# Attention maxima from 32-row strips on the plain keys, with a third query buffer and a new list order

### What does this kernel compute?

```python
xn = x * rsqrt(mean(x * x) + EPS) * norm_w
q = (xn @ w_q) * rf        # 16 heads of 8
k = (xn @ w_k) * rf        # 4 key heads of 8
scores = einsum('brknd,bkmd->brknm', q5, k) / scale
scores = where(causal, scores, -inf)
s = einsum('brknm,bkmd->brknd', softmax(scores), v)
x = x + s @ w_o
...   # then a routed feed-forward of 8 experts, a gated scan layer, a channel mixer
```

### What was edited?

The masked keys KZ and their writes are gone. A stage of the maxima now makes, for two heads, four products of 32 rows: two blocks of 128 queries with 256 keys each, each head into a PSUM bank of its own, and takes two banks of the ring. VectorE reduces one head's bank per step, 128 columns and 256 columns. The shifted scores read KS directly; the row of ones that KZ carried is added as KS is written. QS has three buffers instead of two, and KS two instead of one. The schedule adds 0.12 us when TensorE goes from one form of product to another, its grain is 0.3 instead of 0.1, HELD has new figures and FIRST is replaced.

```diff
-    "spm": ("PE", 0.52, None), "spe": ("ACT", 0.5, None), "kzp": ("POOL", 1.04, None), "kza": ("ACT", 1, None),
-    "vm": ("PE", 0.83, None), "va": ("ACT", 0.18, None), "mxm": ("PE", 0.25, None), "mxr": ("DVE", 0.74, None),
+    "spm": ("PE", 0.52, None), "spe": ("ACT", 0.5, None),
+    "vm": ("PE", 0.83, None), "va": ("ACT", 0.18, None), "mxm": ("PE", 0.26, None), "mxr": ("DVE", 0.56, None),
...
-    "atm": ("PE", 0.45, None), "ate": ("ACT", 0.92, "exp"), "causal": ("POOL", 0.72, None),
-    "pv": ("PE", 0.75, None), "ot": ("ACT", 0.5, None), "nrt": ("PE", 0.45, None), "nrd": ("DVE", 0.5, None),
+    "atm": ("PE", 0.26, None), "ate": ("ACT", 0.92, "exp"), "causal": ("POOL", 0.72, None),
+    "pv": ("PE", 0.66, None), "ot": ("ACT", 0.5, None), "nrt": ("PE", 0.45, None), "nrd": ("DVE", 0.5, None),
...
-HOP, SWITCH, GRAIN = 0.08, 1.3, 0.1
+FORM, TURNED = {"mxm": "rows", "atm": "rows", "pv": "columns"}, 0.12
+HOP, SWITCH, GRAIN = 0.08, 1.3, 0.3
...
-            switch = SWITCH if wants and table != wants else 0.0
+            switch = SWITCH if wants and table != wants else TURNED if engine == "PE" and form != FORM.get(stage) else 0.0
...
     def maxima(b, g):
-        for u in range(3):
-            yield stage("mxm", b, g, u, takes=[(RR, "mx", (b, g, u), ("mx_red", b, g, u))],
-                        after=[("kzp", b), ("kza", b), ("spe", b // 2, g)] + ([("mh", b - 2)] if b > 1 else []))
-            yield stage("mxr", b, g, u)
+        for u in range(2):
+            yield stage("mxm", b, g, u, takes=[(RR, "mx", (b, g, 2 * u + n), ("mx_red", b, g, 2 * u + n)) for n in range(2)],
+                        after=[("spe", b // 2, 4), ("spe", b // 2, g)] + ([("mh", b - 2)] if b > 1 else []))
+            for n in range(2):
+                yield stage("mxr", b, g, 2 * u + n)
...
-    QS = [sb(f"QS{k}", [128, 4, CH], R, where=part) for k in range(2)]
+    QS = [sb(f"QS{k}", [128, 4, CH], R, where=part) for k in range(3)]
...
-    KZ = [sb(f"KZ{k}", [128, 4, S], R, where=part) for k in range(2)]
-    KS = sb("KS", [128, CH], R, where=part)
+    KS = [sb(f"KS{k}", [128, CH], R, where=part) for k in range(2)]
...
         def mxm(b, g, u):
...
-            pe.matmul(bk.rearrange("p (j n) -> p j n", n=wd), q, ks, start=True, stop=True).then_inc(sems["mx_mm"], 1)
+            for blk in range(2):
+                for j in (2 * u, 2 * u + 1):
+                    r = slice(32 * j, 32 * j + 32)
+                    q = QS[c % 3][r, g, n0 + 128 * blk:n0 + 128 * blk + 128]
+                    m = pe.matmul(bank("mx", b, g, j)[:, S * blk:S * blk + S], q, KS[c % 2][r, n0:n0 + S], start=True, stop=True)
+            m.then_inc(sems["mx_mm"], 1)
...
-            for j in range(CH // wd):
-                s = slice(wd * j, wd * j + wd)
-                m = dve.tensor_tensor_reduce(JK[n % 2][:, s], bk[:, s], CM[:, 256 - wd:256] if wd == 128 else CM[:, 0:256], -1.0, 3.0e38,
-                                             ALU.add, ALU.min, o[:, j:j + 1])
+            for blk, s in enumerate((slice(0, 128), slice(S, 2 * S))):
+                m = dve.tensor_tensor_reduce(JK[n % 2][:, s], bk[:, s], CM[:, 0:256] if blk else CM[:, 128:256], -1.0, 3.0e38,
+                                             ALU.add, ALU.min, mt[:, blk, g, j:j + 1])
...
+                act.activation(KS[c % 2][:, :], bank("sp", c, g), ACT.Identity, bias=col(C_ON)).then_inc(sems["qs"], 1)
```

More of the change, by code:

```diff
@@ L28 @@
 N1 = C1 * (2 * CH // TR) - E + 1
-C_ID, C_MEAN, C_CEN, C_RF, C_L, C_BM, C_ON, C_EPS = 0, 128, 256, 384, 640, 704, 708, 712
-NCONST = 716
+C_ID, C_MEAN, C_CEN, C_RF, C_L, C_ON, C_EPS = 0, 128, 256, 384, 640, 704, 708
+NCONST = 712
 S_UT, S_KE, S_TH = 0, 128, 136
@@ L51, in constants @@
             c[32 * j + 8 * k:32 * j + 8 * k + 8, C_RF:C_RF + S] = rf.T
-        c[32 * j:32 * j + 32, C_BM + j] = 1.0
-        c[32 * j + 24:32 * j + 26, C_ON + j] = 1.0
+        c[32 * j + 24:32 * j + 26, C_ON] = 1.0
     c[:, C_L:C_L + 64] = (np.arange(8)[None, :] < np.arange(8)[:, None]).reshape(1, 64)
@@ L102 @@
 FIRST = {
[L103 to L112, removed]
+    **dict.fromkeys(("pjm", "pjt", "pjh", "pjl",), -29.0),
+    **dict.fromkeys(("spm", "spe",), -13.0),
+    **dict.fromkeys(("vm", "va",), -81.0),
+    **dict.fromkeys(("mxm", "mxr",), 119.0),
+    **dict.fromkeys(("mh", "qmt", "qma",), 5.0),
+    **dict.fromkeys(("atm", "ate", "causal",), -41.0),
+    **dict.fromkeys(("pv", "ot",), -5.0),
+    **dict.fromkeys(("nrt", "nrd",), -21.0),
+    **dict.fromkeys(("rtm", "rtl", "rt_sig", "rt_cmp", "rt_tie", "rt_rank", "rt_sum", "rt_out",), -64.0),
+    **dict.fromkeys(("htt", "hta",), 30.0),
+    **dict.fromkeys(("lc", "ln_sq", "ln_var", "ln_rs", "ln_norm", "ln_mod",), 79.0),
+    **dict.fromkeys(("rms_sq", "rms_var", "rms_rs", "rms_norm",), 43.0),
+    **dict.fromkeys(("plan_tiles", "plan_bias", "plan_rows",), -42.0),
+    **dict.fromkeys(("gelu",), 22.0),
+    **dict.fromkeys(("down", "ev",), 29.0),
+    **dict.fromkeys(("tw",), 11.0),
+    **dict.fromkeys(("load_late",), 26.0)
 }
@@ L144, in take, with frees @@
         return k, prior
-    def free(self, done):
+    def frees(self, done):
         at = []
@@ L152, in free @@
                 at.append((max(ends, default=0.0), n, k))
-        return (min(at)[2], min(at)[0]) if at else (None, None)
+        return sorted(at)
+    def free(self, done):
+        at = self.frees(done)
+        return (at[0][2], at[0][0]) if at else (None, None)
 class Plan:
@@ L204, in arrange @@
 def arrange(P, jobs, done, grain, first, banks=(), more={}):
-    free, table, live = {}, None, []
+    free, table, form, live = {}, None, None, []
     jobs = [(ready, list(job)) for ready, job in jobs]
@@ L225, in arrange @@
             for n, (ring, *_) in enumerate(takes):
-                k, when = ring.free(done)
-                if k is None or sum(r is ring for r, *_ in takes) > 1 and n and len(ring.ids) < 2:
+                nth = sum(r is ring for r, *_ in takes[:n])
+                if len(ring.frees(done)) <= nth:
                     gone = True
                     break
-                start = max(start, when + HOP)
+                start = max(start, ring.frees(done)[nth][0] + HOP)
             if gone:
                 continue
-            switch = SWITCH if wants and table != wants else 0.0
+            switch = SWITCH if wants and table != wants else TURNED if engine == "PE" and form != FORM.get(stage) else 0.0
             score = (round((start + switch) / grain), -tail[(stage, *key)])
@@ L250, in arrange @@
         table = wants or table
+        if engine == "PE":
+            form = FORM.get(stage)
         x[2] = end + HOP
@@ L263 @@
     "wq": "wq", "pj_mm": "pjm", "pj_tt": "pjt", "hi": "pjh", "lo": "pjl", "sp_mm": "spm", "qs": "spe", "v_mm": "vm", "va": "va",
-    "kz_p": "kzp", "kz_a": "kza", "mx_mm": "mxm", "mx_red": "mxr", "mh": "mh", "qm_tp": "qmt", "qm": "qma",
+    "mx_mm": "mxm", "mx_red": "mxr", "mh": "mh", "qm_tp": "qmt", "qm": "qma",
     "at_mm": "atm", "at_exp": "ate", "causal": "causal", "pv": "pv", "ot": "ot", "ot_tp": "nrt", "sn": "nrd", "st_tp": "stt", "st": "sta",
@@ L332, in copies @@
     def copies(c, g):
-        busy = [] if c < 2 or g == 4 else [("mxm", 2 * c - 3, g, u) for u in range(3)] + [("qma", 2 * c - 3, g // 2)]
-        if g == 4 and c:
-            busy = [("kzp", 2 * c - 1), ("kza", 2 * c - 1)]
+        busy = [] if c < 3 or g == 4 else [x for b in (2 * c - 6, 2 * c - 5) for x in (("mxm", b, g, 0), ("mxm", b, g, 1), ("qma", b, g // 2))]
+        if g == 4 and c > 1:
+            busy = [("atm", b, u) for b in (2 * c - 4, 2 * c - 3) for u in range(6)]
         yield stage("spm", c, g, takes=[(RR, "sp", (c, g), ("qs", c, g))],
@@ L343, in values @@
         yield stage("va", c)
-    def keys(b, name):
-        yield stage(name, b, after=[("spe", b // 2, 4)] + ([("atm", b - 2, u) for u in range(6)] if b > 1 else []))
     def maxima(b, g):
-        for u in range(3):
-            yield stage("mxm", b, g, u, takes=[(RR, "mx", (b, g, u), ("mx_red", b, g, u))],
-                        after=[("kzp", b), ("kza", b), ("spe", b // 2, g)] + ([("mh", b - 2)] if b > 1 else []))
-            yield stage("mxr", b, g, u)
+        for u in range(2):
[3 more added lines that the diff above has]
+                yield stage("mxr", b, g, 2 * u + n)
     def highest(b):
-        yield stage("mh", b, after=[("mxr", b, g, 2) for g in range(4)] + ([("qmt", b - 1, h) for h in range(2)] if b else []))
+        yield stage("mh", b, after=[("mxr", b, g, 3) for g in range(4)] + ([("qmt", b - 1, h) for h in range(2)] if b else []))
     def shifted(b, h):
@@ L443, in turn_weights @@
         for n in range(6):
-            yield stage("tw", n, takes=[(RR, "tw", (n,), ("tw_hi", n))], after=[("up", "s", NS - 1, 3)])
+            yield stage("tw", n, takes=[(RR, "tw", (n,), ("tw_hi", n))], after=[("up", "s", NS - 1, 3), ("load_late",)])
     def shared_units(ring, cs, after=()):
@@ L456, in shared_units @@
```

(46 more changed lines are left out.)

### What did one profiled run look like?

How to read it: one execution, slowest core, us unless ns; L and a number is a source line. 1 busy time by engine, 2 the same in 40 slices (tenths; PEclk the granted TensorE clock), 3 DMA queues, 4 the chain that set the end, 5 groups by cost and what they waited for, 6 DMA issues and landing times.

```text
span 845.6 us, 12452 instructions
## 1 busy us (share of the span) xinstructions
PE 767.1 (91%) x3726; PEld 467.5 (55%) x3726; DVE 483.8 (57%) x1862; ACT 485.2 (57%) x741; POOL 365.4 (43%) x540
## 2 busy tenths in 40 slices
PE   5989999999898788988999999996988899999995
PEld 4444354444454454555988899984654544444432
DVE  3398987679874768854353222212335479665472
ACT  2758665776567435546534555541656778862464
POOL 6336544454339557572541111135437373230273
PEclk9999998999999967989999999997989999999998
DMA  9990000000001000014875567611001010000003
GB/s 292 381 321 1 2 1 0 2 2 1 1 1 33 19 26 26 7 32 149 258 217 152 170 209 211 186 41 40 26 25 43 15 38 8 0 1 0 0 13 88
DMA packets 59711, 64.18 MB, mean 76 GB/s; under 512 B 6330, under 2 KB 42524, under 8 KB 59644
## 3 DMA queue, kind: packets, MB, share of 16 engines
q1 hardware_dynamic: 53266, 49.84, 18.9%
q0 software_dynamic: 6320, 13.53, 5.2%
q10 hardware_dynamic: 58, 0.02, 0.0%
HBM read 35.18 MB, written 28.18 MB: 75 GB/s over the span
## 4 chain that ended last, share of the span: by engine, by line
PE 63%; DVE 11%; issue 8%; ACT 7%; POOL 6%; another core or an unknown queue 2%; DMA 1%; POOLq 0%; SPq 0%; DVEq 0%; ACTq 0%
PE PS L1045 11%; PE PS L1034 8%; DVE JK L1237 5%; PE PS L908 4%; PE PS L1108 3%; PE PS L1115 3%; PE PS L946 3%; PE PS L1101 3%; PE PS L851 3%; POOL expert_rows L1863 3%; PE PS L857 2%; PE PS L863 2%; PE PS L1031 2%; PE PS L931 2%
## 5 line engine op out<-in xcount | busy, mean ns | idle before, releaser
L1237 DVE CUSTOM_DVE_ANT_0 JK<-PS,CM 128x256 bf16<-128x256 f32 (+1 forms) x512 | 147.8, 353 | 24.6 <-PE PS L908 22.6
L1717 ACT ACTIVATE GF<-PS,XN 128x256 f32<-128x256 f32 x156 | 73.8, 474 | 77.3 <-PE PS L1034 71.0
L908 PE MATMUL PS<-KZ,QS 128*128 128x512 f32 x192 | 90.1, 514 | 11.0 <-DVE MX L1237 6.4
L1045 PEld LDWEIGHTS PS<-WD,GF 128*128 128x128 f32 x624 | 91.2, 193 | 10.3 <-ACT GF L1717 2.5
L1045 PE MATMUL PS<-WD,GF 128*128 128x128 f32 x624 | 95.8, 277 | 1.1 <-ACT GF L1717 1.1
L1034 PE MATMUL PS<-XS,WU 128*128 128x256 f32 x312 | 94.6, 386 | 1.0 <-DVE XS L1461 0.6
L1817 POOL TENSOR_SCALAR H<-xc,MOD 128x256 f32<-128x256 f32 x56 | 33.3, 605 | 139.6 <-DVE xc L1206 139.5
L1671 ACT ACTIVATE PA<-PS 128x1024 f32<-128x1024 f32 x64 | 64.3, 1024 | 39.4 <-PE PS L931 38.1
L1854 POOL TENSOR_SCALAR_AFFINE_SELECT PA<-PA 128x256 f32<-128x256 f32 x128 | 51.6, 430 | 78.1 <-ACT PA L1671 76.5
L1863 POOL DMA_INDIRECT expert_rows<-five,IU x64 | 63.8, 997 | 36.0 <-DVE IU L1342 19.7
L1868 POOL DMA_DIRECT2D expert_out<-YT x39 | 21.6, 553 | 119.2 <-DVE YT L1472 117.9
(11 more groups left out here) (283 smaller groups left out, 1594.2 us busy)
## 6 DMA issues: line engine op xcount, KB each, us to landing
expert_rows<-five SPq DMA_DIRECT2D x16, 1024.0 KB, 12.7
WU<-in_L_ffn_up_w SPq DMA_DIRECT2D x39, 256.0 KB, 2.7
WD<-in_L_ffn_down_w SPq DMA_DIRECT2D x39, 256.0 KB, 3.1
XT<-expert_rows SPq DMA_DIRECT2D x39, 128.0 KB, 3.2
expert_out<-YT POOLq DMA_DIRECT2D x39, 128.0 KB
PA<-in_L_attn_x SPq DMA_DIRECT2D x8, 256.0 KB, 5.4
out<-yo SPq DMA_DIRECT2D x8, 256.0 KB, 2.3
expert_rows<-five,IU POOLq DMA_INDIRECT x64
```

The lines of the kernel that those rows point to most:

```text
L908: pe.matmul(bk.rearrange("p (j n) -> p j n", n=wd), q, ks, start=True, stop=True).then_inc(sems["mx_mm"], 1)
L1045: m = pe.matmul(bk[:, b], g[:, b], wd[:, k, :], start=(k == 0 and t == 0), stop=(k == 3 and t == TB - 1 and kind == "t"))
L1237: m = dve.tensor_tensor_reduce(JK[n % 2][:, s], bk[:, s], CM[:, 256 - wd:256] if wd == 128 else CM[:, 0:256], -1.0, 3.0e38, ALU.add, ALU.m ...
L1717: act.activation(GF[slot["gf", kind, u, k]][:, 0:n], bank("up", kind, u, k)[:, 0:n], ACT.Gelu, bias=bias).then_inc(sems["gelu"], 1)
```

### How long did it take before?

| | value |
|---|---|
| median of 3 runs | 857.8 us |
| profiled execution, its time | 847.37 us |
| its span | 845.6 us |
| TensorE (PE) busy | 767.1 us, 91% |
| VectorE (DVE) busy | 483.8 us, 57% |
| ScalarE (ACT) busy | 485.2 us, 57% |
| GpSimd (POOL) busy | 365.4 us, 43% |
| mean granted clock | 0.949 |

### What was expected?

TensorE's queue was taken to set the pace in the attention stage, VectorE's maxima next. The sum 857.8 - 18 - 3 + 8 + 3 - 5 gave 843 us, range 824 to 862 us.

### Did it help?

Slower: a run takes 4.9% more time than it did.

The changed kernel takes 894.37 us, the median of 10 runs (885.67 to 899.83), against 854.07 us for the kernel before in 10 runs (844.75 to 862.38). The ratio, which compares the fast runs alone and so is not the quotient of the two medians, is 1.0494, with a 95% interval of 1.0432 to 1.0557: slower, well outside the forecast range of 824 to 862 us. The profiled execution has a span of 895.6 us.

What follows compares the result with a forecast made beforehand.

Steps and rivals of the forecast that it cites:

- The saving on TensorE: Attention, products of the maxima: 192 wide products at 46 us become 128 groups of four 32-row products at 28 us, 18 us less.
- The turns between forms: TensorE's queue: a product after one of another form takes 0.19 us longer; about 40 more such cases, 8 us added.
- its way to a slower kernel: Attention: nearly all 128 groups alone between full-height products, 49 us, kernel about 880 us; slower by over 2% had chance 0.08.
- Masked keys gone: Attention: their writes vanish, 18 us on GpSimd and 19 us on ScalarE, bringing only a shorter start of each batch.
- Pairs of banks: Attention: each new group takes two PSUM banks of a ring of four; waits for banks take back perhaps 3 us.
- The new order: The replaced order of work: said to be worth a few us more, entered in the sum as 5 us less.
- third query buffer: Attention: takes waits off the next chunk, perhaps 3 us less.

### Why was the prediction wrong?

**The kernel slowed because its 32-row products lowered TensorE's granted clock, and, second and smaller, because the new list leaves TensorE waiting in the expert stage.** The time went from 854.07 to 894.37 us, a ratio of 1.0494 (1.0432 to 1.0557). With the products of the maxima made 32 rows high in the kernel before, and not one instruction moved, it took 881.41 us, a ratio of 1.0393, and its mean granted clock was 0.885 instead of 0.949. With two full-height products put back in place of each four strips in the changed kernel, in its own order and banks, the clock rose from 0.889 to 0.931 and the time fell to 871.15 us, a ratio of 1.028. With four full-height products, which gave TensorE 27 us more work in that group, the clock was 0.949 and the time 878.51 us, a ratio of 1.0364. With the expert stage's older list alone put back into the changed kernel it took 871.96 us, a ratio of 1.0311. By differences of ratios, times 854 us, the form and number of the products are worth 18 us and the expert list 16 us of the 42 that the ratio says, give or take 10 and 8 us. Of the 16 us only 8 lie in the expert stage; the rest lies in stretches whose order was the same. Some 16 of the 42 us have no run of their own.

**The saving on TensorE was near its size, and the clock that it cost was left out.** The forecast took 18 us off for fewer column passes, from 46 to 28 us; the group's busy time fell by 17.4 us, from 90.1 to 72.7. That the differences agree so well is partly luck, since busy time counts a product's whole stay and the two figures stand at different clocks, 0.92 and 0.79. The step that failed is that these us were taken off the time as though the rest of TensorE's work kept its pace. At a mean clock of 0.949 some 86 us of the kernel before run at 1.2 GHz; at 0.889 it is 199 us, and with two full-height products put back, at 0.931, it is 119 us. What such time costs can be read from the kernel before with 32-row products: 116 us more of it, and 31 us more of span (876.6 against 845.6 us), about 0.27 us each. By that price, an estimate from two profiled executions, the changed kernel's 113 us more come to some 30 us, which swallow the 18 us and more. This clock was a column in the table of before, 0.97, 0.96 and 0.84 by stretch, and no term of the sum used it.

**The turns between forms were mis-sized and are not the cause.** The forecast put a turn at 0.19 us and expected about 40 more of them, 8 us, and its way to a slower kernel, 880 us, was 256 turns. Counted along TensorE's queue there are 246 in all, instead of 250: most groups of the maxima stand beside other 32-row products. The kernel before with 32-row maxima has fewer turns, 223, and is 3.9% slower. So the 880 us of that way came near the 894.37 us measured by luck, with the wrong mechanism.

**Masked keys gone: right, with no gain that can be seen.** The forecast was 18 us less on GpSimd and 19 us less on ScalarE, on engines that don't set the pace. ScalarE's busy time fell by 19.0 us and GpSimd's by 23.0 us, and the kernel slowed all the same.

**Pairs of banks: right in kind, a third of the size.** The forecast gave 3 us to waits for them. TensorE's idle time in front of the products of the maxima rose by 9.2 us, from 11.0 to 20.2, and VectorE's maxima end most of it. With the expert list put back, which leaves the attention as it was, this idle time was 20.1 us. The Trainium skill says, in TensorEngine Tiling (Array Packing), Restrictions and Gotchas, that row tiles write to different banks and so raise the pressure on PSUM; the trace agrees as far as it goes, with these 20.2 us against 11.0, though no run changed the banks alone. It doesn't carry the whole result: with four full-height products this idle time was 21.6 us and the kernel 11 us faster, though TensorE's group was busy for 27 us more.

**The new order was booked as 5 us of gain with no row behind it.** It cost time where the prediction never looked. From the last residual write to the last up product of the experts it takes 182.5 us instead of 173.0, though no instruction there has changed; with its older list it takes 174.3 us. Four kernels with the older expert list took 172.1 to 174.5 us there, and four with the new one 181.6 us or more. In one stretch of 20 us TensorE was busy for 15.57 us with the new list and for all 20 with the older one. A replaced table of priorities is a change to every stage that it schedules. The new list on the otherwise unchanged kernel took 944.35 us, a ratio of 1.1125, and the older list on the strips 906.74 us, more than the 894.37 us of the new one: neither list did well on the other's kernel.

What stays open: with two full-height products for each four strips the last residual is at 397.0 us, still 10.7 us later than the 386.3 us of before, although TensorE has fewer column passes to do, and the clock from 50 to 380 us is still 0.88 and not 0.92. The order in the attention, the pairs of banks and the third query buffer, for which the forecast took off 3 us, were not taken apart. Nor was what in the 32-row form lowers the clock.

### What carries over to other kernels?

Before narrow products replace full-height ones, look at the granted clock by stretch: where it already dips, price the loss of clock for all of TensorE's work there against the passes saved, since here 17 us of passes saved came with 113 us more at 1.2 GHz. When a list of priorities is replaced, compare each stage that it orders, also those whose instructions are untouched, and judge a list on the kernel that it is meant for.

### What did the runs show of the hardware?

The height of the products moved TensorE's granted clock. In the stretch from 50 to 380 us, 192 products of 512 columns gave a granted clock of 0.92 with 128 rows each and 0.76 with 32 rows, in the same order and banks. In the changed kernel, 512 products of 256 columns gave 0.79 as 32-row strips, two at a time, and 0.93 as full-height products that can't run side by side. That last kernel had 27 us more of TensorE's time in the group (99.5 against 72.7) and took 878.51 us against 894.37.

The values in the operands differ between these kernels too: the 32-row products that gave 0.76 read one head's keys and, for the others, zeros, while those that gave 0.79 read all the keys. The lower clock came with either.

The strips themselves do run side by side: a group of four products of 256 columns takes 0.25 us in the chain of waits when it follows another 32-row product, where one product of 512 columns took 0.24 us before, 0.43 us when it follows column strips, and 0.45 us when it follows full-height products. The chain of the changed kernel (start us, us, what):

```profile
144.74 0.81 PE PS L907 x8
145.55 0.42 PE PS L947 x2
145.97 0.25 PE PS L922 x4
```

```profile
108.36 0.83 PE PS L907 x8
109.20 0.45 PE PS L922 x4
...
140.84 0.99 PE PS L962 x8
141.84 0.43 PE PS L922 x4
```

Line 907 is of full-height products, line 962 of column strips, and line 947 a shifted score.

A packed product is cheap by its own duration, and its price stands in the clock of its neighbours.
